# A Swin block on eight cores: the opening order of all engines written out, set-up work as steps of its own

## The chip, the cores and the metric

The kernel runs on the 8 cores of one Trainium2 chip, two dies of four cores. Each core works on two of 16 images and no core talks to another. The metric is device time in microseconds (us) of the slowest core; a change of this kernel of less than about 2% can't be told from none.

## The reference

One shifted-window transformer block on x (16 x 192 x 56 x 56, float32): a layer norm over the 192 channels, a roll by 3 in both image directions, windows of 7 x 7 = 49 tokens, attention of six heads of 32 channels with a bias table and, where a window crosses the rolled edge, a mask of -100; then projection, the residual sum, a second layer norm and an MLP (192 to 768 to 192, exact gelu) with its residual sum.

```python
qkv = (xw @ qkv_w.T + qkv_b)                        # xw: the normed, rolled windows
attn = softmax(einsum(q * SCALE, k) + rpb + mask)
x = shortcut + roll_back(einsum(attn, v) @ proj_w.T + proj_b)
x = x + gelu(_ln(x, norm2_g, norm2_b) @ fc1_w.T + fc1_b) @ fc2_w.T + fc2_b
```

## The kernel before

**Tiling.** A core's two images are cut into 8 turns; a turn is one row of 8 windows in both images, 392 tokens each. Channels 0 to 127 of each image and channels 128 to 191 of both images together make three tiles of 128 x 392. Every weight and every activation that meets in a product is split into two float16 parts, a high half (written by ACT) and a low half (the rest, written by DVE). So a turn's product of 128 outputs takes five products of 128 x 392 for each image.

**A turn on the engines.** DVE takes statistics of the tokens (`statistics_1`, `deviation_1`), POOL makes the inverse deviation and normalises (`inverse_1`, `normalise_1`; for turn 0 DVE and ACT normalise), PE transposes to channels (`to_channels_1`), ACT and DVE write the two halves (`normed_hi_1`, `normed_lo_1`), PE makes queries, keys and values (`queries_keys`; `queries_keys_45` for heads 4 and 5; `values`), ACT and DVE write their halves. PE makes scores in six steps; for each of six tiles DVE adds the bias table (`biased`) and takes row maxima, POOL subtracts them, ACT takes the exponent, DVE sums and inverts, POOL multiplies (`normalise`). PE transposes the probabilities (`turn_probs`, eight steps, copied by ACT and DVE) and applies them (`attend`), then projects. POOL has added the projection bias to the residual (`shortcut`) before DVE adds the product (`projected`). The second norm goes the same way (`to_tokens_2` to `normed_lo_2`), then `hidden` (PE), `activate` (ACT, gelu and its high half), `hidden_lo` (POOL), `contract` (PE), `contracted` (DVE) and the store.

**What sets the order.** Each engine runs one list of steps (step, index, turn) in strict order and waits at semaphores. `plan()` makes the four lists before the program is built: a list scheduler with a length for each step, needs between steps (`NEEDS`), ranks, and the eight PSUM banks dealt out tile by tile (`BANK`, `BEFORE`: `wait_bank`, line 480, waits until the last tile of a bank has been read). Where the planner expects PE to be idle before a tile it puts zero products (`WARM`; line 489, 82 in all) ahead of it.

**Set-up.** Weights arrive as float32 and are split by the kernel: `qkv_weights_hi`/`_lo` (lines 839, 1039), `fc1_weights_hi`/`_lo` (846, 1027, with the projection's weights in them), `fc2_weights_hi`/`_lo` (854, 1035). They are no steps of the planner: each is called at the end of some step's function. `fc1_weights_hi` runs on ACT behind `queries_keys_45_hi` 1 of turn 0, `fc1_weights_lo` on DVE behind `row_maxima` 1 of turn 0, `fc2_weights_hi` behind `exponent` 1, `fc2_weights_lo` behind `projected` 2. The biases of qkv (6 groups of 128 columns) and of fc1 (6 groups) get the layer norm's own bias through the weights by float32 products of one column (`biases`, line 606), two for each group: all six of qkv ahead of the first `queries_keys`, the six of fc1 ahead of `scores` 2 of turn 0. The bias tables of the softmax are built on POOL: two kinds (plain, and with the mask of the last turn) of three head pairs each. The host sends each mask once; SP loads it three times (line 556, line 563), and `softmax_biases` (line 1285) adds the table in place, one instruction for each head pair.

**Loads.** SP issues half of turn 0's tokens, the identity, qkv weights, the table, three plain masks, turn 1's tokens, the late weights (line 559), turn 0's channels, fc2's weights (line 561), three late masks and the channels of turns 1 and 2 (line 537), in this order. ACT issues the other half of turn 0's tokens, the vectors, qkv weights and, behind `normed_hi_1` 2 of a turn, the tokens of the next turn but one.

## Time and profile before

| | us |
|---|---|
| median of two runs | 413.76 (412.26 to 415.26) |
| the profiled execution | 414.45 |
| its slowest core (core 1), first to last instruction | 412.7 |
| the other cores | 407.8 to 412.1 |

| engine, of the slowest core | busy us | share |
|---|---|---|
| PE (TensorE, products and transposes) | 385.9 | 94% |
| DVE (VectorE) | 284.7 | 69% |
| POOL (GpSimd) | 275.7 | 67% |
| ACT (ScalarE) | 272.5 | 66% |

The shares are averages over the span; the page's slices show the first quarter less full than the rest. "Granted clock" is the share of TensorE's full speed (2.4 GHz) that the throttle granted: 1.00 or 0.50, and a mean between them where a stretch holds both. A name such as ACTq or SPq is the part of an engine that issues. L489 is line 489 of the kernel.

### The profile page before, as it was taken

How to read it: one execution, taken by the hardware profiler on the slowest of the kernel's cores; microseconds unless marked ns; L12 is line 12 of the kernel's file. 1: busy time of each engine (PE TensorE's matmuls, PEld its weight loads, DVE VectorE, ACT ScalarE, POOL GpSimd, SP SyncE). 2: the span in 40 equal slices, each digit the busy share in tenths (PEclk: the TensorE clock that was granted, in tenths of full speed). 3: DMA queues.
4: the chain of work that ended last, by engine and by line, in shares of the span. 5: the costliest groups of instructions: out<-in, count | busy, mean ns of one | idle time of the engine just before them, and what ended most of it. 6: DMA issues, size and time to landing. Idle time of an engine off the chain costs nothing.

```text
span 412.7 us, 14281 instructions; the slowest of 8 cores (407.8 to 412.7 us)
## 1 busy us (share of the span) xinstructions
PE 385.9 (94%) x5572; PEld 259.6 (63%) x5572; DVE 284.7 (69%) x813; ACT 272.5 (66%) x580; POOL 275.7 (67%) x346
## 2 busy tenths in 40 slices
PE   6895979887899999999999999999999999999996
PEld 2664645656556865686668666766686657665553
DVE  5354477799785799579958994898289918846601
ACT  1521513545788868886888689768977796687490
POOL 7339049346639974898499849984984399457491
PEclk9568759898999999999999999999999999999999
DMA  7970100001000112010301130003000300010001
GB/s 212 264 237 2 58 3 3 3 2 55 6 2 3 62 49 71 3 59 7 117 3 29 36 118 2 6 3 118 0 4 4 118 2 4 2 60 2 29 32 60
DMA packets 5682, 19.09 MB, mean 46 GB/s; under 512 B 766, under 2 KB 2174, under 8 KB 5616
## 3 DMA queue, kind: packets, MB, share of 16 engines
q1 hardware_dynamic: 4544, 13.85, 10.4%
q10 hardware_dynamic: 1072, 4.32, 3.5%
q8 instruction: 46, 0.75, 0.8%
q14 instruction: 20, 0.16, 0.1%
HBM read 13.35 MB, written 4.82 MB: 44 GB/s over the span
## 4 chain that ended last, share of the span: by engine, by line
PE 78%; POOL 5%; DVE 4%; DMA 4%; issue 3%; SPq 3%; ACT 2%; ACTq 0%; DVEq 0%; POOLq 0%
PE ps L594 27%; PE ps L813 18%; PE ps L590 6%; PE ps L703 5%; PE ps L602 5%; DMA xs<-in_x_win 4%; PE ps L757 4%; PE ps L643 4%; PE ps L489 4%; PE ps L738 4%; POOL h_lo L1357 2%; PE ps L632 1%; POOL xs L1349 1%; POOL xtok L1328 1%; PE ps L633 1%
## 5 line engine op out<-in xcount | busy, mean ns | idle before, releaser
L1357 POOL TENSOR_TENSOR h_lo<-gelu,h_hi 128x392 f16<-128x392 f32 x96 | 88.9, 929 | 22.8 <-ACT h_hi L969 21.0
L1373 POOL TENSOR_TENSOR probs<-expd,row_inv 128x392 f32<-128x392 f32 x48 | 39.3, 844 | 43.1 <-DVE row_inv L1235 43.1
L969 ACT ACTIVATE gelu<-ps,bias 128x392 f32<-128x392 f32 x96 | 59.2, 616 | 4.2 <-PE ps L594 4.2
L1349 POOL TENSOR_TENSOR xs<-xs,vec 128x784 f32<-128x784 f32 (+1 forms) x32 | 36.6, 1167 | 37.6 <-DMA xs<-in_x_win 37.6
L969 ACT ACTIVATE h_hi<-ps,bias 128x392 f16<-128x392 f32 x96 | 59.6, 621 | 0.0
L813 PE MATMUL ps<-h_hi,w_hi 128*128 128x392 f16 (+1 forms) x192 | 48.2, 335 | 0.8 <-issue 0.5
L813 PE MATMUL ps<-h_hi,w_lo 128*128 128x392 f16 (+1 forms) x192 | 47.5, 329 | 0.0
L813 PE MATMUL ps<-h_lo,w_hi 128*128 128x392 f16 (+1 forms) x192 | 47.5, 329 | 0.0
L1364 POOL TENSOR_TENSOR logits<-logits,row_max 128x392 f32<-128x392 f32 x48 | 39.5, 842 | 6.4 <-DVE row_max L1222 6.3
L1080 DVE BATCH_NORM_STATS2 stats<-ps 98x6 f32<-98x192 f32 x64 | 18.7, 351 | 34.2 <-PE ps L633 34.1
L880 ACT ACTIVATE x_tok<-ps,shift,rstd 98x192 f32<-98x192 f32 x60 | 25.8, 511 | 17.1 <-POOL shift L1301 16.7
L1298 POOL TENSOR_TENSOR rstd<-var,power_sb 98x4 f32<-98x4 f32 (+1 forms) x25 | 29.8, 1191 | 10.8 <-DVE less L1091 10.8
L928 ACT ACTIVATE q_full<-ps,bias 128x392 f16<-128x392 f32 x16 | 9.4, 588 | 40.1 <-PE ps L594 40.1
L594 PE MATMUL ps<-x2a_hi,wa_hi 128*128 128x392 f16 x96 | 31.7, 331 | 0.4 <-DVE o L1128 0.3
L594 PE MATMUL ps<-x,wb_lo 128*128 128x392 f16 x96 | 31.6, 329 | 0.0
L594 PE MATMUL ps<-x2a_lo,wa_hi 128*128 128x392 f16 x96 | 31.6, 329 | 0.0
L594 PE MATMUL ps<-x,wb_hi 128*128 128x392 f16 x96 | 31.6, 329 | 0.0
L594 PE MATMUL ps<-x2a_hi,wa_lo 128*128 128x392 f16 x96 | 31.6, 329 | 0.0
L889 ACT COPY turned<-ps 64x294 f32<-64x294 f32 x64 | 21.2, 402 | 15.4 <-PE ps L738 15.4
L1116 DVE COPY turned<-ps 64x294 f32<-64x294 f32 x64 | 26.7, 465 | 5.8 <-PE ps L738 4.5
L703 PEld LDWEIGHTS ps<-k_hi,q_full 32*49 32x49 f16 x1536 | 21.9, 100 | 12.5 <-issue 10.4
L1230 DVE TENSOR_REDUCE row_sum<-expd 128x8 f32<-128x392 f32 x48 | 24.7, 541 | 6.8 <-ACT expd L977 6.5
(148 smaller groups left out, 1054.6 us busy)
## 6 DMA issues: line engine op xcount, KB each, us to landing
xs<-in_x_win SPq DMA_DIRECT2D x8, 588.0 KB, 4.0
out_dram<-xs SPq DMA_DIRECT2D x7, 588.0 KB, 2.9
xtok<-in_x_tok ACTq DMA_DIRECT2D x6, 588.0 KB
score_bias<-in_mask SPq DMA_DIRECT2D x6, 196.0 KB, 12.7
xtok<-in_x_tok SPq DMA_DIRECT2D x1, 588.0 KB
out_dram<-xs SPq DMA_DIRECT2D x3, 196.0 KB, 1.9
stage<-in_w_fc SPq DMA_DIRECT2D x1, 576.0 KB, 17.0
stage_a<-in_w_a SPq DMA_DIRECT2D x1, 480.0 KB, 12.4
```

The costliest lines, as they stand in the source:

```text
L590: nc.tensor.matmul(d, a, w[:, cols], start=start, stop=stop))
L594: nc.tensor.matmul(d, w[:, cols], a, start=start, stop=stop))
L703: return nc.tensor.matmul(bank("s", n, t)[rows, win], q_full[tile][r, q_part, win], k[tile][r, win], start=product == 0, stop=product == 2 ...
L813: last = nc.tensor.matmul(dst[side(par) if part == 2 else slice(0, CA), 0:T], w2[:, cols], hh[par][:, j, :], start=j == 0 and n == 0, stop ...
L880: act.activation(x2_tok[0:TG, g, cols], bank("yt", g, u)[0:TG, cols], ID, bias=shift2[0:TG, i:i + 1], scale=rstd2[0:TG, i:i + 1]).then_inc ...
L969: act.activation(tile, bank("f", i, m)[:, 0:T], ACT.Gelu, bias=bias[:, BF1 + j:BF1 + j + 1], scale=1.0 / W_SCALE).then_inc(done, 1)
L1116: dve.tensor_copy(turned[par][NP:2 * NP, g, :, 1], by_head(bank("pt", i, u)[NP:2 * NP])).then_inc(pt_second, 1)
L1298: pool.tensor_tensor(rstd[0:TG, cols], var[0:TG, cols], power_sb[0:TG, cols], ALU.pow).then_inc(chain, 1)
L1349: return pool.tensor_tensor(x1, x1, vec[:, col:col + 1].unsqueeze(2).to_broadcast(list(x1.shape)), ALU.add)
L1357: pool.tensor_tensor(h_lo[par][:, j, :], gelu[:, i % HT, :], h_hi[par][:, j, :], ALU.subtract).then_inc(low_done, 1)
L1364: pool.tensor_tensor(rows, rows, row_max[:, n, :].unsqueeze(2) .to_broadcast([128, NW, N]), ALU.subtract).then_inc(s_shifted, 1)
L1373: pool.tensor_tensor(probs[:, par, p].rearrange("p g b n -> p (g b) n")[:, :, 0:N], expd[:, n % PH, :].rearrange("p (w n) -> p w n", n=N), ...
```

## The change

1. The twelve pieces of set-up work become steps of the lists: the qkv weights in four parts (query and key columns first, value columns later, of the two channel parts each), fc1 in two, the projection's weights apart from fc1's, fc2 in two halves, the two table sums, the bias sums. Each has its own semaphore, and the steps that need a piece wait for it. The planner still knows nothing of them: they are in `ONCE`, and `plan()` gives its old lists and banks.
2. A table `OPENING` holds the first steps of all four engines, 116 on PE, 111 on ACT, 177 on DVE and 82 on POOL; `opened_by_hand` puts it ahead of the planner's list, from which these steps are taken out. `OPENING_WARM` replaces the zero products of 18 tiles: 34 in all, where 7 of the planner's stay besides.
3. The bias products of qkv come in two parts: groups 0 and 1 ahead of the first `queries_keys`, groups 2 to 5 at the start of `queries_keys_45` 0, in the bank of the next tile.
4. Each mask is loaded once, and the table sum reads it for all three head pairs, the one in place last.

```diff
+OPENING = {
+    "pe": [
+        ("to_channels_1", 0, 0), ("to_channels_1", 1, 0), ("to_channels_1", 2, 0),
+        ("queries_keys", 0, 0), ("queries_keys", 1, 0), ("values", 0, 0), ("values", 1, 0),
+        ("queries_keys_45", 0, 0), ("scores", 0, 0), ("scores", 1, 0), ("queries_keys_45", 1, 0),
+        ("to_channels_1", 0, 1), ("to_channels_1", 1, 1), ("to_channels_1", 2, 1),
+        ("scores", 2, 0), ("scores", 3, 0), ("scores", 4, 0), ("scores", 5, 0),
+        ("queries_keys", 0, 1), ("queries_keys_45", 0, 1), ("queries_keys", 1, 1),
+        ("queries_keys_45", 1, 1), ("scores", 0, 1), ("scores", 1, 1), ("turn_probs", 0, 0),
...
+    "act": [
+        ("normalise_1", 2, 0), ("normalise_1", 3, 0), ("qkv_weights_hi", 0, 0),
+        ("qkv_weights_hi", 1, 0), ("qkv_weights_hi", 2, 0), ("qkv_weights_hi", 3, 0),
+        ("normed_hi_1", 0, 0), ("normed_hi_1", 1, 0), ("normed_hi_1", 2, 0),
+        ("fc1_weights_hi", 0, 0), ("fc1_weights_hi", 1, 0), ("queries_keys_hi", 0, 0),
+        ("proj_weights_hi", 0, 0), ("queries_keys_hi", 1, 0), ("queries_keys_hi", 2, 0),
+        ("queries_keys_hi", 3, 0), ("fc2_weights_hi", 0, 0), ("values_act", 0, 0),
...
+    "dve": [
...
+        ("qkv_weights_lo", 2, 0), ("normed_lo_1", 0, 0), ("statistics_1", 0, 1),
+        ("statistics_1", 1, 1), ("statistics_1", 2, 1), ("normed_lo_1", 1, 0),
+        ("normed_lo_1", 2, 0), ("qkv_biases_out", 0, 0), ("qkv_weights_lo", 3, 0),
+        ("statistics_1", 3, 1), ("deviation_1", 0, 1), ("fc1_weights_lo", 0, 0),
+        ("fc1_weights_lo", 1, 0), ("queries_keys_lo", 0, 0), ("queries_keys_lo", 1, 0),
+        ("queries_keys_lo", 2, 0), ("values_dve", 0, 0), ("statistics_1", 0, 2),
+        ("statistics_1", 1, 2), ("statistics_1", 2, 2), ("queries_keys_lo", 3, 0),
+        ("values_dve", 1, 0), ("statistics_1", 3, 2), ("proj_weights_lo", 0, 0),
+        ("qkv_biases_out", 1, 0), ("fc2_weights_lo", 0, 0), ("biased", 0, 0),
+        ("queries_keys_45_lo", 0, 0), ("row_maxima", 0, 0), ("queries_keys_45_lo", 1, 0),
+        ("biased", 1, 0), ("deviation_1", 0, 2), ("row_maxima", 1, 0), ("normed_lo_1", 0, 1),
+        ("row_sums", 0, 0), ("normed_lo_1", 1, 1), ("inverse_sums", 0, 0), ("normed_lo_1", 2, 1),
...
+    "pool": [
+        ("inverse_1", 0, 0), ("sum_tables", 0, 0), ("inverse_1", 0, 1), ("normalise_1", 0, 1),
+        ("normalise_1", 1, 1), ("normalise_1", 2, 1), ("normalise_1", 3, 1), ("shortcut", 0, 0),
+        ("shortcut", 1, 0), ("subtract_max", 0, 0), ("subtract_max", 1, 0), ("inverse_1", 0, 2),
+        ("normalise_1", 0, 2), ("normalise_1", 1, 2), ("subtract_max", 2, 0), ("normalise", 0, 0),
+        ("subtract_max", 3, 0), ("normalise", 1, 0), ("subtract_max", 4, 0), ("normalise", 2, 0),
+        ("subtract_max", 5, 0), ("shortcut", 0, 1), ("normalise", 3, 0), ("normalise", 4, 0),
...
+        ("add_fc2_bias", 0, 0), ("subtract_max", 5, 1), ("normalise", 3, 1),
+        ("sum_late_tables", 0, 0), ("normalise", 4, 1), ("normalise", 5, 1),
+        ("add_fc2_bias", 1, 0), ("inverse_1", 0, 3), ("normalise_1", 0, 3), ("hidden_lo", 0, 0),
...
+OPENING_WARM = {("qk", 0, 0): 4, ("s", 2, 0): 0, ("pt", 0, 0): 1, ("pt", 3, 0): 1, ("pt", 4, 0):
+    1, ("pt", 5, 0): 1, ("pt", 6, 0): 4, ("o", 0, 0): 1, ("pj", 0, 0): 3, ("yt", 2, 0): 3, ("v",
+    2, 1): 2, ("s", 0, 1): 5, ("pt", 0, 1): 2, ("pt", 2, 1): 1, ("pt", 4, 1): 0, ("nt", 0, 2): 1,
+    ("nt", 1, 2): 2, ("ql", 0, 2): 2}
+
+def opened_by_hand(order, warm):
+    for engine, first in OPENING.items():
+        order[engine] = first + [step for step in order[engine] if step not in first]
+    warm.update(OPENING_WARM)
...
-            for p in range(PH):
-                sp.dma_start(score_bias[:, 0, p, :], mask[:, 0]).then_inc(bias_table_in, 16)
+            sp.dma_start(score_bias[:, 0, 0, :], mask[:, 0]).then_inc(bias_table_in, 16)
...
-                    biases(bank(*BIAS_TILE)[:, T:], OQ, BF1, BETA1)
-                    pe.wait_ge(qkv_ready, 1)
+                    biases(bank(*BIAS_TILE)[:, T:], OQ, range(2), BETA1, qkv_bias_full)
...
+                if t == 0:
+                    pe.wait_ge(qkv_ready, 2)
+                if t == 0 and i == 0:
+                    wait_bank("ql", 1, 0)
+                    biases(bank("ql", 1, 0)[:, T:], OQ, range(2, BF1), BETA1, qkv_bias_full)
+                if t == 0 and i == 1:
+                    pe.wait_ge(qkv_bias_ready, 2)
...
+                for p in reversed(range(PH)):
+                    last = pool.tensor_tensor(windows(score_bias[:, kind, p, :]),
+                                              windows(score_bias[:, kind, 0, :]),
+                                              rpb_sb[:, N * p:N * p + N].unsqueeze(1)
                                               .to_broadcast([128, NW, N]), ALU.add)
```

## Rows read from the trace of the kernel before

**Rows 1.** Stretches: start:end, length, busy us of each engine (instructions), granted clock, DMA share, GB/s.

```profile
0.00:34.00 34.00, 27.98 (x232) 19.61 (x234) 17.40 (x67) 10.06 (x18) 17.95 (x24) 0.75 0.77 216
34.00:115.00 81.00, 64.95 (x1032) 45.90 (x1027) 58.82 (x163) 35.79 (x79) 44.08 (x63) 0.85 0.06 17
80.00:100.00 20.00, 14.70 (x202) 11.79 (x203) 19.17 (x55) 8.99 (x21) 8.91 (x13) 0.93 0.01 2
115.00:400.00 285.00, 283.65 (x4248) 188.81 (x4242) 206.74 (x582) 224.07 (x479) 210.14 (x257) 1.00 0.10 34
```

**Rows 2.** Chain of waits that ended last: start, length, what it was.

```profile
5.81 0.89 SPq L559
11.78 17.60 DMA xs<-in_x_win
35.98 3.89 POOL xtok L1328 x8
42.20 6.87 PE ps L489 x30
52.60 0.84 issue
53.44 1.95 PE ps L703 x128
63.85 1.82 PE ps L602 x20
```

**Rows 3.** Instructions of POOL in order of time: start, length, what, [idle before <-releaser].

```profile
29.45 4.54 POOL L1349 TENSOR_TENSOR xs<-xs,vec 128x784 f32<-128x784 f32 x4 [2.93 <-DMA xs<-in_x_win]
...
39.83 1.64 POOL L1364 TENSOR_TENSOR logits<-logits,row_max 128x392 f32<-128x392 f32 x2
...
66.91 2.75 POOL L1292 TENSOR_TENSOR score_bias<-score_bias,rpb_sb 128x392 f32<-128x392 f32 x3
```

**Rows 4.** Instructions of DVE in order of time.

```profile
16.12 1.04 DVE L1163 TENSOR_TENSOR xna_lo<-ps,xna_hi 128x392 f16<-128x392 f32 x2
...
23.22 2.17 DVE L1065 BATCH_NORM_STATS2 stats<-xtok 98x6 f32<-98x192 f32 x8
...
46.39 1.02 DVE L1024 SCALAR_TENSOR_TENSOR wa_lo<-stage_a,gain,wa_hi 128x768 f16<-128x768 f32 x1 [10.73 <-ACT wa_hi L851]
...
51.59 1.02 DVE L1230 TENSOR_REDUCE row_sum<-expd 128x8 f32<-128x392 f32 x2
...
90.67 1.35 DVE L1024 SCALAR_TENSOR_TENSOR w_lo<-stage,w_hi 128x1152 f16<-128x1152 f32 x1
```

**Rows 5.** Instructions of PE in order of time.

```profile
16.83 0.42 PE L610 MATMUL ps<-vec,stage_a 128*128 128x1 f32 x2
...
22.83 0.51 PE L594 MATMUL ps<-xna_hi,wa_hi 128*128 128x392 f16 x1
...
33.24 0.21 PE L703 MATMUL ps<-k_hi,q_full 32*49 32x49 f16 x4
...
57.85 0.48 PE L594 MATMUL ps<-xna_hi,wa_hi 128*128 128x392 f16 x1
...
65.61 4.15 PE L489 MATMUL ps<-zeros 128*128 128x392 f16 x24
...
73.38 1.90 PE L738 MATMUL ps<-ident_sb,probs 113*128 113x113 f32 x9
...
115.12 0.34 PE L594 MATMUL ps<-x2a_hi,wa_hi 128*128 128x392 f16 x1
```

**Rows 6.** Shorter stretches, columns as in rows 1.

```profile
50.00:52.00 2.00, 2.00 (x15) 1.90 (x14) 1.94 (x4) 0.00 (x0) 0.00 (x0) 1.00 0.00 0
52.00:54.00 2.00, 1.16 (x56) 1.09 (x60) 2.00 (x8) 0.00 (x0) 1.20 (x2) 0.68 0.00 0
54.00:58.00 4.00, 2.16 (x160) 1.92 (x150) 2.15 (x8) 0.00 (x0) 1.28 (x2) 0.50 0.02 4
```

**Rows 7.** DMA issues by line: transfer, issuing queue, count, KB each, us to landing.

```profile
stage_b<-in_w_b SPq DMA_DIRECT2D x1, 480.0 KB, 14.0
```

More of the change, by code:

```diff
@@ L243, in plan @@
         for step in STEPS:
-            for i in range(STEPS[step][1]):
+            for i in range(0 if step in ONCE else STEPS[step][1]):
                 waiting.setdefault((engine_of(step, i, s), step), []).append((step, i, s))
@@ L257, in ready @@
         for need in needs:
[L258 removed]
+            if need[0] in ONCE or not 0 <= need[2] < PAIRS:
                 continue
@@ L473, in swin_block @@
         order, BANK, BEFORE, _, _, WARM = plan()
+        opened_by_hand(order, WARM)
         BIAS_TILE = next(tile for tile in BANK
@@ L561, in _ @@
             sp.dma_start(stage_2[:, :], w_fc2).then_inc(fc2_in, 16)
-            for p in range(PH):
-                sp.dma_start(score_bias[:, 1, p, :], mask[:, 1]).then_inc(late_table_in, 16)
+            sp.dma_start(score_bias[:, 1, 0, :], mask[:, 1]).then_inc(late_table_in, 16)
             for s in range(1, X_TILES):
@@ L604, in weights_still_64, with biases @@
                 return last
-            def biases(dst, col, count, beta):
-                for n in range(count):
+            def biases(dst, col, groups, beta, full):
+                for n in groups:
                     cols = slice(col + 128 * n, col + 128 * n + 128)
@@ L614, in biases @@
                                             start=False, stop=True)
-                last.then_inc(bias_full, 1)
+                last.then_inc(full, 1)
             def warm_up(count):
@@ L717, in scores @@
                         pe.wait_ge(late_in, 32)
-                        biases(bank("s", first, t)[:, T:], OF1, HT, BETA2)
+                        biases(bank("s", first, t)[:, T:], OF1, range(HT), BETA2, fc1_bias_full)
                     if i == 2:
@@ L788, in hidden @@
                     wait_bank("f", n, m)
+                if m == 0 and i == 0:
+                    pe.wait_ge(fc1_ready, 2)
                 if i == 0:
@@ L1025, in weights_lo @@
                                                  ALU.mult, ALU.subtract)
-            def fc1_weights_lo():
-                for part, (hi, lo, stage) in enumerate(((wa_hi, wa_lo, stage_a),
-                                                        (wb_hi, wb_lo, stage_b))):
-                    dve.wait_ge(fc1_hi, 2 * part + 2)
-                    weights_lo(hi, lo, stage, slice(OF1, OPJ), gain[:, 2 + part:3 + part])
-                    last = weights_lo(hi, lo, stage, slice(OPJ, NWT), W_SCALE)
-                last.then_inc(fc1_ready, 1)
@@ L1035, in fc2_weights_lo @@
-            def fc2_weights_lo():
-                dve.wait_ge(fc2_hi, 1)
-                weights_lo(w2_hi, w2_lo, stage_2, slice(0, HT * C), W_SCALE).then_inc(fc2_ready, 1)
-            def qkv_weights_lo():
-                for part, (hi, lo, stage) in enumerate(((wa_hi, wa_lo, stage_a),
-                                                        (wb_hi, wb_lo, stage_b))):
-                    dve.wait_ge(qkv_hi, part + 1)
-                    last = weights_lo(hi, lo, stage, slice(0, OF1), gain[:, part:part + 1])
-                last.then_inc(qkv_ready, 1)
@@ L1046, in biased_by, with fc1_weights_lo, proj_weights_lo @@
-            def biased_by(src, lo, hi, scale):
+            halves = ((wa_hi, wa_lo, stage_a), (wb_hi, wb_lo, stage_b))
+            def fc1_weights_lo(t, part):
+                dve.wait_ge(fc1_hi, part + 1)
+                weights_lo(*halves[part], slice(OF1, OPJ), gain[:, 2 + part:3 + part]
+                           ).then_inc(fc1_ready, 1)
+            def proj_weights_lo(t, i):
+                dve.wait_ge(proj_hi, 2)
+                for part in range(2):
+                    last = weights_lo(*halves[part], slice(OPJ, NWT), W_SCALE)
+                last.then_inc(proj_ready, 1)
@@ new lines, in fc2_weights_lo, with qkv_weights_lo, qkv_biases_out @@
+            def fc2_weights_lo(t, i):
+                dve.wait_ge(fc2_hi, i + 1)
+                weights_lo(w2_hi, w2_lo, stage_2, fc2_part(i), W_SCALE).then_inc(fc2_ready, 1)
+            def qkv_weights_lo(t, i):
+                dve.wait_ge(qkv_hi, i + 1)
+                weights_lo(*halves[i % 2], qkv_part(i), gain[:, i % 2:i % 2 + 1]
+                           ).then_inc(qkv_ready, 1)
+            def qkv_biases_out(t, i):
+                dve.wait_ge(qkv_bias_full, i + 1)
+                lo, hi = ((0, 2), (2, BF1))[i]
+                biased_by(bank(*(BIAS_TILE, ("ql", 1, 0))[i])[:, T + lo:], lo, hi, QKV_SCALE,
+                          qkv_bias_ready)
@@ L1048, in biased_by, with fc1_biases_out @@
+            def fc1_biases_out(t, i):
+                dve.wait_ge(fc1_bias_full, 1)
+                dve.wait_ge(s_full, 8)
+                biased_by(bank("s", 2, 0)[:, T:], BF1, BF1 + HT, 1.0, fc1_bias_ready)
+            def biased_by(src, lo, hi, scale, ready):
                 given = vec[:, BIAS_IN + lo:BIAS_IN + hi]
@@ L1214, in biased @@
                                          ALU.add).then_inc(s_biased, 1)
-                if t == 0 and n == 2:
-                    dve.wait_ge(bias_full, 2)
-                    biased_by(bank("s", n, t)[:, T:], BF1, BF1 + HT, 1.0)
             def row_maxima(t, n):
```

254 lines of the change are left out of this document (189 added, 65 removed), and 20 rows, old and new, of the table OPENING.

## Prediction

> **What bounds the kernel now.** I began with the stretches of the span [rows 1]. From 115 to 400 us PE is busy 283.65 of 285.00 us at granted clock 1.00: nothing there is to be had from another order of the same instructions. From 34 to 115 no engine is full (PE 64.95 of 81, DVE 58.82), only DVE comes near it from 80 to 100 us (19.17 of 20.00). The diff touches only this opening. So the question is by how much the first `hidden` product of turn 0, at 115.12 us [rows 5], comes earlier; what follows it is PE work of about the same amount.
>
> Second, the chain of waits up to 60 us [rows 2]. The reader should see three things that are not work of the chain: 17.60 us that end on an x_win load, 3.89 us of normalising turn 1 on POOL behind it, and 6.87 us of zero products on PE. POOL's queue explains the first two [rows 3]: it does the shortcut sums of turns 0, 1 and 2 before it touches the statistics of turn 1, and the load for turn 2 ends only at 29.4; the first scores are done at 33.45 [rows 5], and their row maxima are subtracted only at 39.83. DVE's queue explains the third [rows 4]: it waits 10.73 us for ACT's piece of the fc1 weights, which ACT reaches only behind the exponents that POOL delayed; row sums of turn 0 and the low halves of turn 1's normed input stand behind that wait, until 51.59. PE's list [rows 5] shows what follows: 30 zero products and 12 products for the fc1 biases fill the hole, and turn 1's first q/k product comes at 57.85.
>
> **The change part by part**, on the profiled execution (414.45 us; its slowest core spans 412.7, 1.7 lie around it; the median of the two runs, 413.76, is 0.7 below it).
>
> *First q/k products.* Only 2 of 6 bias groups stay ahead of them. The six take from 16.83 to 22.83 [rows 5], 1.0 each: 18.8 after two. Four zero products follow; 20 products of that width take 6.3 us behind 22.83, so 1.25 for four: 20.1. The other gate is DVE: it now does three statistics of turn 1 (1.6; eight instructions of such kind take 2.17 [rows 4], three steps are six) between the low halves, which ended at 17.2 [rows 4]. The token load that they read has no landing of its own in the trace. It is issued before the late weights, which land at 5.81 + 14.0 = 19.8 [rows 2, 7], and two mask loads of 196 KB less stand ahead of both, 1.9 us at the 216 GB/s of this stretch [rows 1]. Bounds for the delay: 1.6 (landed already) and 3.0; both leave the low halves ready by 20.3. I take 20.2: 2.6 earlier than now.
>
> *Up to the first scores.* From the first q/k product to the end of the first two score steps (33.24 + 0.21 = 33.45 [rows 5]) it is 10.6 us now. Into this stretch come four bias groups (0.59 each by fc1's set, which runs from 49.07, where the zero products end, to 52.60 for six [rows 2]: 2.4) and one 64-column product set (0.9; 1.82 for two [rows 2]). 20.2 + 10.6 + 2.4 + 0.9 = 34.1, 0.65 later than now. ACT's new fc1 pieces, which wait for the 19.8 landing at the latest, end by 21.7, as the first q/k tile is done (21.9): hidden. The fc2 piece stands behind all four q/k tiles in ACT's queue (27); its load is the next but one behind the late weights, 1164 KB more, 5.5 us at the 216 GB/s, so it is there by 25.3: hidden. If all these loads came 3 us later, those 3 us would show. DVE's earlier set-up (fc1 1.9, projection 0.6, half of fc2 0.7, turn 2's statistics 2.2) fills its idle time; added up from 20.2 it is free at about 33.2, just ahead of the scores. The turn 2 tokens must have landed by 28. Bounds: nothing, or 2 us, as the last opening load ends at 29.4 [rows 2]. I take nothing, since ACT issues that load right behind turn 0's normed input.
>
> *Scores to the low halves of turn 1.* POOL has now done the table sum, the statistics and normalisation of turn 1 (5.8 us) and one shortcut (2.3) by about 30, and nothing holds the subtraction. DVE needs, up to the last low half: nine instructions of about 0.52 (1.02 for two row sums [rows 4]), one of 1.17, one deviation of 1.2, one reciprocal of 0.15: 7.2. 34.1 + 7.2 = 41.3 instead of 51.6. The wait of 10.73 is gone, since its weights were done by 24.
>
> *PE to turn 1's q/k.* 34.1 + 0.9 (second 64-column set) + 2.2 (transposes of turn 1, as at 40.01 to 42.20 now) + 3.5 (the fc1 bias products, 49.07 to 52.60) + four score steps at 0.97 (1.95 for two [rows 2]) = 44.6, instead of 57.85; the low halves at 41.3 are no longer late. What clock this runs at is the open price. In the rows the granted clock falls from 1.00 to 0.68 and then 0.50 right behind the 3.5 us of bias products, in which PE was busy 2.00 of 2.00 [rows 6], and stays there over 54 to 58. I take it so again, with bounds of full clock (5 us less: 2 on the scores, 3 on the q/k products) and of half clock for longer (below).
>
> By the Trainium skill ("TensorE: Matmul & The Clock Gate", section "What's actually happening") the throttled state is the default and a busy PE releases it; by that sentence a PE busy 2.00 of 2.00 would keep the full clock behind the bias products, and the result would be 391. The rows show the clock falling behind just that stretch, and the sum goes by them.
>
> *Turn 1's q/k to the first transposed probabilities.* 57.85 to 65.61 is 7.75 [rows 5]: 52.35. Then 24 zero products (4.15) become 5 (0.85), then two score steps (1.3): 54.5, against 73.38. POOL must have normalised three tiles by then: now the tokens of turn 2 and the second table sum (2.75 at 66.91 [rows 3]) stand ahead of them. In the new order ten POOL instructions of 0.82 and 3.8 of turn 2's statistics and half normalisation lead from the first subtraction (35.5) there: 47.5. Late by nothing; next in line is DVE's copy of the transposes.
>
> *To the end of the projection sums.* 73.38 to 90.67 [rows 4, 5] is 17.3: attention of turn 0 and the projection, with the same order in the main. 71.8.
>
> *To `hidden`.* 90.67 to 115.12 is 24.45; fc2's low half (1.35 [rows 4]) leaves it: 23.1, so 94.9. POOL's late table sum (2.75) now stands in this stretch, ahead of the last normalised tiles of turn 1, while turn 3's statistics and normalisation (5.9) move behind them; I count the pair at nothing, bounds +2.75 and -3.
>
> *Against DVE's load.* DVE was busy 58.8 us between 34 and 115 [rows 1]. 2.5 of fc1, 0.7 of fc2 and 2.2 of statistics move ahead of that: 53.4 remain in 61 us, 88%. That is above its average of 73% now, below the 96% of its fullest 20 us. A queue that full adds waits: I add 2, so `hidden` at about 97, 18 earlier. 414.45 - 18 = 396.4; at the median's distance **396**.
>
> The mask loads (two fewer of 196 KB for each table) and SP's queue, four issues shorter, are counted in the loads above. The late masks follow every load of the chain except x_win of turns 1 and 2, whose sums no longer lead it. POOL's three table sums stay three instructions of the same size. PE's 82 planned zero products become 41; on the chain they cost what is counted above, elsewhere they filled waits.
>
> **The rivals.**
> *DVE becomes the bound of the opening.* For it: 88% needed. If DVE only reaches 75% from 34 us on, about today's average, 53.4 / 0.75 = 71 us, `hidden` at 105, gain 10; at 70%, 110, gain 5. Time 404 to 409, about 406, mostly no change. Against it: the idle time in its queue now ends mostly on the two waits that go. 0.18.
> *The clock stays low: slower.* PE has, by its list at full clock, about 38 us of work between the first scores and `hidden`: ten score steps 4.5, fc1 biases 3.5, two q/k sets 10.4, transposed probabilities and attention of two turns 9.2, values 3.3, projection 2.7, other transposes 4.8. With half the zero products gone it could run at 0.50 throughout, as it did from 54 to 58: 77 us from 34, to 111, plus some 13 of waits in which PE has no input: 124, 9 later than now, 423. It decides from about two thirds of that work at half clock; a third costs 10 at most and ends at 405. Against it: from 80 to 100 us, with waits of 1 to 2 us in PE's list, it still averages 0.93 [rows 1]. 0.05.
> *The order does not bind.* PSUM banks are still dealt out by the planner in its old order, so a step put earlier may wait for the same last reader as before, and the opening falls back to today's milestones except for the bias products and masks: 2 to 4 us, 411. Against it: the waits that go are waits for data and for places in a queue, not for a bank [rows 2 to 4]. 0.07.
> *More than forecast.* Full clock behind the bias products and the last tiles 3 us earlier: 386 to 388. 0.08.
>
> **How the numbers follow.** Forecast (389 to 403) 0.62, rivals 0.18, 0.05, 0.07, 0.08 as above. 396 is the time of the likeliest case. Of its range, low: the clock bound and the table pair, 396 - 8 = 388, rounded to 387. High: the loads 3 late, DVE at 75%: 408. That leaves out the slow clock, the unbinding order and the very best, less than 2 in 10. About 2% (8 us) is what can be told from no change here. Faster: the forecast, the better case, and a third of the DVE rival: 0.77. Same: the rest of the DVE rival and the unbinding order: 0.18. Slower: the clock, 0.05.
>
> **What would show it.** Right: first q/k product at 20 to 21; first scores done near 34, no earlier than now; no DVE wait over 3 us for ACT's weights; POOL's first subtraction within 2 us of the row maxima; turn 1's q/k near 45; `hidden` at 93 to 100; then 297 to 298 us as before. Wrong: a granted clock of 0.50 over most of 45 to 95; DVE above 95% there with `hidden` beyond 103; a new wait of several us for tokens or fc2 weights on DVE or ACT before the first scores; or gaps on PE after `hidden`, where POOL now mixes turn 3's normalisation with the low halves of the gelu.

## Result, and the profile after

| | us |
|---|---|
| changed kernel, median | 394.66 |
| kernel before, runs beside it | 414.62 |
| ratio | 0.951 (95% interval 0.948 to 0.954) |
| the profiled execution | 394.66 |
| its slowest core (core 0), first to last instruction | 392.9 |

The change makes the kernel 20 us faster; the forecast was 396, in a range of 387 to 408. The profiled executions compare as 414.45 to 394.66. The first `hidden` product of turn 0 comes at 94.32 us instead of 115.12, which is 20.8 earlier; from there to the end the span takes 298.6 us instead of 297.6, 1.0 more. So the time came from the opening alone, as the diff suggests. These are steps of the slowest core; by the medians of the eight cores `hidden` comes at 90.5 instead of 112.9. Some executions fall into a slower state, in which cores of one die show a lower granted clock; the ratios leave these out, and of experiment 5 this leaves a single execution.

Stretches of the changed kernel (start:end, length, busy us of PE, PEld, DVE, ACT and POOL with their instructions, granted clock, DMA share, GB/s), which answer to [rows 1]:

```profile
0.00:34.00 34.00, 26.26 (x176) 16.78 (x180) 23.48 (x81) 13.60 (x27) 20.10 (x29) 0.84 0.66 193
34.00:94.30 60.30, 54.27 (x1063) 38.59 (x1052) 53.99 (x153) 32.65 (x74) 39.20 (x50) 0.89 0.07 23
60.00:80.00 20.00, 16.95 (x297) 12.78 (x286) 18.66 (x52) 10.06 (x24) 11.91 (x16) 1.00 0.01 3
94.30:380.00 285.70, 284.27 (x4241) 189.36 (x4241) 210.15 (x582) 224.08 (x478) 213.57 (x264) 1.00 0.10 34
```

From 34 us to `hidden` PE was busy 64.95 of 81 us before and is busy 54.27 of 60.30 now. So of the 20.7 us, 10.0 are idle time of PE that went (16.05 to 6.03), and 10.7 are busy time. Most of the latter are zero products: in these stretches PE is busy 17.39 us with 82 of them before and 8.84 with 37 now (the lists hold 41). DVE, 73% busy there before, is at 90%. Behind `hidden` PE is as full as it was.

The chain of waits up to 55 us, which answers to [rows 2] (start, length, what it was):

```profile
0.73 4.86 DMA xtok<-in_x_tok
...
20.65 6.41 PE ps L796 x20
...
42.25 2.21 PE ps L915 x131
44.46 1.46 issue
...
46.30 3.42 PE ps L796 x10
...
53.88 0.94 PE ps L686 x5
```

The three items that were not work of the chain are gone from it: the 17.60 us that ended on an x_win load, POOL's 3.89 of normalising, and 6.87 of zero products. What is left of zero products on this stretch is 0.94.

POOL and then DVE in order of time, for [rows 3, 4] (start, length, engine, line, operation, [idle before <-releaser]):

```profile
22.72 2.35 POOL L1524 TENSOR_TENSOR rstd<-var,power_sb 98x8 f32<-98x8 f32 x1 [6.46 <-DVE less L1322]
...
36.75 0.84 POOL L1587 TENSOR_TENSOR logits<-logits,row_max 128x392 f32<-128x392 f32 x1 [5.16 <-DVE row_max L1444]
...
85.43 2.77 POOL L1516 TENSOR_TENSOR score_bias<-score_bias,rpb_sb 128x392 f32<-128x392 f32 x3
```

```profile
22.55 1.01 DVE L1241 SCALAR_TENSOR_TENSOR wa_lo<-stage_a,gain,wa_hi 128x768 f16<-128x768 f32 x1
...
32.31 0.34 DVE L1241 SCALAR_TENSOR_TENSOR wa_lo<-stage_a,wa_hi 128x192 f16<-128x192 f32 x1
...
35.10 0.57 DVE L1436 SCALAR_TENSOR_TENSOR logits<-ps,score_bias 128x392 f32<-128x392 f32 x1 [1.24 <-PE ps L915]
...
42.14 0.52 DVE L1392 TENSOR_TENSOR xna_lo<-ps,xna_hi 128x392 f16<-128x392 f32 x1
...
71.72 1.54 DVE L1461 SCALAR_TENSOR_TENSOR xs<-ps,xs 128x392 f32<-128x392 f32 x3
```

POOL now waits for the row maxima (5.16 us) instead of being waited for: it subtracts at 36.75, where it did so at 39.83. DVE's fc1 weights are done at 24.5 with no wait ahead of them, where it had waited 10.73 us, up to 46.39.

PE in order of time, for [rows 5]:

```profile
20.65 0.49 PE L796 MATMUL ps<-xna_hi,wa_hi 128*128 128x392 f16 x1 [2.06 <-DVE xna_lo L1392]
...
46.30 0.49 PE L796 MATMUL ps<-xna_hi,wa_hi 128*128 128x392 f16 x1
...
55.80 1.03 PE L950 MATMUL ps<-ident_sb,probs 113*128 113x113 f32 x9
...
94.32 0.33 PE L796 MATMUL ps<-x2a_hi,wa_hi 128*128 128x392 f16 x1
```

Shorter stretches, for [rows 6], columns as above:

```profile
38.00:40.00 2.00, 2.00 (x14) 1.90 (x14) 1.93 (x13) 1.61 (x4) 0.20 (x1) 1.00 0.30 65
40.00:42.00 2.00, 2.00 (x10) 1.94 (x10) 1.91 (x4) 0.53 (x1) 2.00 (x2) 0.57 0.60 237
42.00:46.00 4.00, 2.54 (x188) 2.39 (x191) 3.07 (x10) 0.00 (x0) 3.25 (x8) 0.50 0.02 6
46.00:50.00 4.00, 3.99 (x29) 1.66 (x30) 3.60 (x10) 1.55 (x4) 3.29 (x5) 0.50 0.02 6
52.00:54.00 2.00, 2.00 (x18) 0.89 (x16) 2.00 (x6) 1.66 (x5) 1.81 (x2) 1.00 0.00 0
```

PE was busy without a gap from 38 to 42, with the fc1 bias products (37.78 to 42.25), and the clock fell in them, where in [rows 6] it fell behind them.

What binds the opening now is another engine. From 65.67 to 81.76 us the chain of waits runs through DVE's instructions with no other engine between them, and in the stretch from 60 to 80 above DVE is busy 18.66 of 20.00 us and PE 16.95.

### The profile page after: what moved, and what is told of

It reads as the page before. It is cut to its first block, busy times and chain, and to the rows that moved or that the text cites. A ratio compares the mean times of both kernels' runs of the same rounds, so it can differ in the third digit from the quotient of the medians.

```text
span 392.9 us, 14210 instructions; the slowest of 8 cores (386.6 to 392.9 us)
## 1 busy us (share of the span) xinstructions
PE 374.3 (95%) x5531; PEld 250.1 (64%) x5531; DVE 289.3 (74%) x818; ACT 273.1 (70%) x583; POOL 276.6 (70%) x346
## 4 chain that ended last, share of the span: by engine, by line
PE 80%; DVE 9%; POOL 4%; issue 3%; ACT 2%; DMA 1%; ACTq 0%; DVEq 0%; POOLq 0%
PE ps L796 28%; PE ps L1027 18%; PE ps L792 6%; PE ps L915 6%; PE ps L804 5%; PE ps L969 5%; PE ps L950 4%; PE ps L845 3%; POOL h_lo L1580 3%; PE ps L834 1%; DVE stats L1296 1%; DMA xtok<-in_x_tok 1%; PE ps L686 1%; DVE stats L1311 1%; PE ps L814 1%
## 5 line engine op out<-in xcount | busy, mean ns | idle before, releaser
L1587 POOL TENSOR_TENSOR logits<-logits,row_max 128x392 f32<-128x392 f32 x48 | 39.7, 842 | 11.3 <-DVE row_max L1444 11.1
L1195 ACT ACTIVATE expd<-logits 128x392 f32<-128x392 f32 x48 | 23.1, 525 | 14.3 <-POOL logits L1587 14.2
L1469 DVE SCALAR_TENSOR_TENSOR xs<-ps,xs 128x392 f32<-128x392 f32 x24 | 13.3, 555 | 21.8 <-PE ps L1027 21.1
L915 PE MATMUL ps<-k_hi,q_full 32*49 32x49 f16 x1536 | 26.3, 190 | 2.2 <-issue 2.2
## 6 DMA issues: line engine op xcount, KB each, us to landing
stage_b<-in_w_b SPq DMA_DIRECT2D x1, 480.0 KB, 12.5
```

The lines of the kernel that those rows point to most:

```text
L915: return nc.tensor.matmul(bank("s", n, t)[rows, win], q_full[tile][r, q_part, win], k[tile][r, win], start=product == 0, stop=product == 2 ...
L1587: pool.tensor_tensor(rows, rows, row_max[:, n, :].unsqueeze(2) .to_broadcast([128, NW, N]), ALU.subtract).then_inc(s_shifted, 1)
```

## Experiments

The theory after the result: the gain is the two waits that the forecast named, POOL's queue and DVE's wait for the fc1 weights, and the zero products behind them, which are lost time once the waits are gone. The rival: the gain is spread over the rest (DVE's set-up moved early, the bias products in two parts, the masks). Two kernels do one part alone on the kernel before, two more join parts; five undo one part of the changed kernel, one takes its zero products out, and two move a step of it further. A difference "from the changed kernel" is the difference of the two ratios times 414.6 us. Rows are those of each kernel's slowest core. The cores of one execution reach the same step several us apart (in the changed kernel turn 1's first q/k product at 41.34 to 46.30, `hidden` at 88.52 to 94.32), so medians of the eight cores stand beside a step where it matters.

**1. POOL's order alone, on the kernel before.** The residual's bias sums of turns 1 and 2 go behind subtractions; `behind` is a helper that moves steps of a list behind another.

```diff
+order["pool"] = behind(order["pool"], ("subtract_max", 0, 1), [("shortcut", 0, 1), ("shortcut", 1, 1)])
+order["pool"] = behind(order["pool"], ("subtract_max", 4, 1), [("shortcut", 0, 2), ("shortcut", 1, 2)])
```

> The kernel before, with POOL's shortcut sums of turns 1 and 2 moved behind the first subtractions of turn 1; nothing else changed. Theory (the two waits of the opening lie in series): the statistics and normalisation of turn 1 end some 7 us earlier, the first row maxima are subtracted near 36 instead of 39.8, ACT reaches the fc1 weights some 4 us earlier, the low halves of turn 1 are done near 47 instead of 51.6, first q/k product of turn 1 near 53.5: about 4 us less, 410. Rival (DVE's wait is made by ACT's set-up alone): no change, 414. Rival (POOL's queue was the whole loss): 10 us less or more, 404.

Measured: 408.14 us, ratio 0.984 (0.980 to 0.988), 6.7 us gained, more than expected. `hidden` came at 106.43. POOL and PE of this kernel, in order of time:

```profile
32.55 1.65 POOL L1372 TENSOR_TENSOR logits<-logits,row_max 128x392 f32<-128x392 f32 x2
45.17 1.64 POOL L1381 TENSOR_TENSOR probs<-expd,row_inv 128x392 f32<-128x392 f32 x2 [10.97 <-DVE row_inv L1243]
...
33.77 5.14 PE L497 MATMUL ps<-zeros 128*128 128x392 f16 x30
```

The first subtraction is 7.3 us earlier than in [rows 3]. But PE then runs its 30 zero products, which are in its list whether it has to wait or not, with the six bias groups behind them, and POOL next stands 10.97 us for DVE's row sums. DVE's own wait for the fc1 weights is still there, 6.20 us, and ends at 38.76 instead of 46.39.

**2. The fc1 weights alone, on the kernel before.** Their pieces go behind the normed input of turn 0 on both engines: on ACT from `queries_keys_45_hi` to `normed_hi_1`, on DVE from `row_maxima` to `normed_lo_1`.

```diff
+                if t == 0 and i == 2:
+                    fc1_weights_hi()
...
-                if t == 0 and i == 1:
-
-                    fc1_weights_hi()
...
                 if t == 0 and i == 2:
+                    fc1_weights_lo()
...
-                if t == 0 and n == 1:
-
-                    fc1_weights_lo()
```

> The kernel before, with the fc1 and projection weights split behind turn 0's normed input on ACT and DVE instead of behind the 64-column keys and the second row maxima; nothing else changed. Theory: DVE's wait of 10.7 us goes, but POOL still subtracts only at 39.8 and PE still runs its 30 zero products and the bias products up to 52.6, so turn 1's first q/k product comes 2 to 3 us earlier at most: 2 to 4 us less, 411. Rival (that wait was the loss by itself): 8 to 10 us less, 405.

Measured: ratio 0.998 (0.995 to 1.001), 0.9 us gained, which the interval does not tell from nothing; 2 to 4 were expected. DVE and PE of this kernel:

```profile
42.03 1.17 DVE L1157 TENSOR_TENSOR xn<-ps,xn 64x392 f16<-64x392 f32 x2 [4.94 <-ACT xn L913]
...
53.61 0.57 DVE L1211 SCALAR_TENSOR_TENSOR logits<-ps,score_bias 128x392 f32<-128x392 f32 x1 [6.55 <-PE ps L703]
...
42.06 6.37 PE L489 MATMUL ps<-zeros 128*128 128x392 f16 x30
```

DVE has its low halves of turn 1 done at 44.27, 7 us sooner, and then waits 6.55 us for scores that stand behind PE's zero products. The wait of 10.73 us was worth next to nothing by itself: the zero products and bias products of PE's list took its place.

**3. Both together, on the kernel before.**

> The kernel before with both of the other two edits. Theory (the waits lie in series and feed each other): more than the sum of the two, as PE's transposes of turn 1 follow at 35 to 36 and the zero products then run at the full clock: first q/k product of turn 1 near 49, 8 to 10 us less, 405. Rival (independent waits): the sum of the two single gains, about 6 us, 408. Rival (one of them hides the other): no more than the larger one.

Measured: 406.64 us, ratio 0.979 (0.973 to 0.984), 8.8 us gained; `hidden` at 102.76. The two parts alone add up to 7.6; the difference of 1.2 lies inside the interval, so that the two feed each other is not shown.

**4. Both, with two numbers of zero products changed.**

```diff
+WARM["s", 2, 0], WARM["s", 0, 1] = 0, 5
```

> The kernel before with POOL's shortcuts moved and the fc1 weights early, and with 0 instead of 30 zero products ahead of the third score step and 5 instead of 24 ahead of turn 1's scores. Theory (with the waits gone the zero products are themselves on PE's path): turn 1's q/k 5 us earlier than with the two edits alone (48.66), its scores 3 us earlier again: 5 to 8 us less than those two edits gave (0.979 of before), so 398 to 401, most of the way to the changed kernel. Rival (behind the zero products stands the same wait for DVE's low halves and the clock falls): 0 to 3 us less, 403 to 406.

Measured: 399.61 us, ratio 0.965 (0.961 to 0.968), 14.7 us gained; 5.8 of it are the zero products. The first q/k product of turn 1 comes at 45.32, no later than in the changed kernel (46.30), but `hidden` only at 100.54. By the medians the first of these steps is the same in both (43.3), and `hidden` is at 98.6 against 90.5. What still separates them lies between the two. POOL and PE of this kernel there:

```profile
50.47 3.91 POOL L1334 TENSOR_SCALAR xtok<-xtok,rstd,shift 98x192 f32<-98x192 f32 x8
54.34 2.75 POOL L1298 TENSOR_TENSOR score_bias<-score_bias,rpb_sb 128x392 f32<-128x392 f32 x3
57.05 2.45 POOL L1379 TENSOR_TENSOR probs<-expd,row_inv 128x392 f32<-128x392 f32 x3
...
59.42 1.48 PE L747 MATMUL ps<-ident_sb,probs 113*128 113x113 f32 x12
```

The tokens of turn 2 and the late table stand ahead of the first probabilities on POOL, and PE transposes these 3.6 us later than in the changed kernel (55.80). The other 2.6 us come later, up to `hidden`. By the medians 4.9 of 8.1 us are there at the first transposes (57.3 against 52.4). This is read from the traces; none of it was moved alone.

**5. The changed kernel with the planner's 82 zero products.**

```diff
-    warm.update(OPENING_WARM)
```

> The changed kernel with the planner's 82 zero products left as they were (the table of zero products is not applied), all orders as changed. Theory: 30 zero products before the third score step and 24 before the scores of turn 1 stand on PE's path again; they take 5 to 10 us and 4 us, while the clock is higher behind them: 6 to 10 us slower than the changed kernel, 401 to 405. Rival (zero products only fill waits, and hold the clock up): no slower than the changed kernel, 393 to 395.

Measured: 404.54 us, in one execution; so about 10 us are lost, without an interval. PE of this kernel, and the stretch behind 100 us:

```profile
36.50 5.14 PE L685 MATMUL ps<-zeros 128*128 128x392 f16 x30
...
56.25 4.15 PE L685 MATMUL ps<-zeros 128*128 128x392 f16 x24
...
100.00:120.00 20.00, 17.61 (x247) 10.76 (x242) 16.26 (x48) 15.47 (x32) 12.61 (x16) 1.00 0.01 2
```

The two groups hold 54 of the 82 products and 9.3 us. On this core `hidden` comes 5.8 us later (100.13), and 4 more are lost behind it, where PE is busy only 17.61 of 20 us. That holds for two cores alone: on the other six PE is busy 19.53 to 19.89 us in the same stretch, and from `hidden` to the end they take 298.1 to 299.1, no more than the changed kernel. By the medians `hidden` comes at 100.8 instead of 90.5, so the 10 us are lost ahead of it, about the length of the two groups. What holds the two cores up behind it stays open.

**6. No zero products in the lists at all.**

```diff
     warm.update(OPENING_WARM)
+    warm.clear()
```

> The changed kernel without any zero product in the lists (the 26 and 8 at the very start stay). Theory: PE's waits of 0.5 to 2 us in the opening are then empty, the granted clock falls to 0.50 in one to three more stretches between 54 and 94 us, and some of the work there is on the path: 2 to 5 us slower than the changed kernel, 397 to 400. Rival (the clock comes back by itself and the zero products only delay): 1 to 2 us faster, 393.

Measured: 395.36 us, ratio 0.955 (0.949 to 0.961): 1.8 above the changed kernel, which the intervals don't tell from nothing; 2 to 5 were expected. Two stretches:

```profile
58.00:66.00 8.00, 6.87 (x213) 5.69 (x205) 7.78 (x17) 5.46 (x13) 7.69 (x11) 0.83 0.01 4
66.00:74.00 8.00, 7.06 (x57) 5.09 (x55) 7.56 (x22) 2.08 (x6) 4.07 (x6) 0.95 0.01 3
```

The granted clock is 0.83 and 0.95 where the changed kernel has 1.00 in both; on five more cores it is 0.79 in the first stretch, on two 1.00. Still `hidden` comes at 92.33, 2 us sooner than on the changed kernel's slowest core, and by the medians at 91.1, 0.6 later. So the 41 zero products that the changed kernel keeps come with a better clock there; by the time of the whole kernel they are neither a clear gain nor a clear cost.

**7. POOL's six residual sums back ahead of turn 1's statistics.**

```diff
+    order["pool"] = behind(order["pool"], ("sum_tables", 0, 0),
+                           [("shortcut", i, s) for s in range(3) for i in range(2)])
```

> The changed kernel with POOL's shortcut sums of turns 0, 1 and 2 put back ahead of the statistics of turn 1. Theory: the load for turn 2 ends near 27 now, so POOL normalises turn 1 by 37 to 39 instead of 29.3; PE's transposes of turn 1 come 1 to 2 us later, the first subtraction 1 to 3 us later: 1 to 3 us slower than the changed kernel, 396 to 398. Rival (POOL's order is most of the gain): 8 us slower or more, 403.

Measured: 398.70 us, ratio 0.962 (0.959 to 0.964): 4.5 us slower than the changed kernel, more than expected. POOL of this kernel:

```profile
25.20 5.34 POOL L1580 TENSOR_TENSOR xs<-xs,vec 128x784 f32<-128x784 f32 x4 [2.46 <-DMA xs<-in_x_win]
30.51 1.64 POOL L1532 TENSOR_TENSOR rstd<-var,power_sb 98x8 f32<-98x8 f32 x1
...
37.59 0.84 POOL L1595 TENSOR_TENSOR logits<-logits,row_max 128x392 f32<-128x392 f32 x1
```

The subtraction itself is only 0.8 us late. What is late is turn 1, whose tokens are normalised from 32.55 to 37.62 instead of 25.45 to 29.33; its first q/k product comes at 49.71 instead of 46.30, by the medians at 48.7 instead of 43.3.

**8. The fc1 and projection weights back behind the scores.**

```diff
+    order["act"] = behind(order["act"], ("queries_keys_45_hi", 1, 0),
+                          [("fc1_weights_hi", 0, 0), ("fc1_weights_hi", 1, 0), ("proj_weights_hi", 0, 0)])
+    order["dve"] = behind(order["dve"], ("row_maxima", 1, 0),
+                          [("fc1_weights_lo", 0, 0), ("fc1_weights_lo", 1, 0), ("proj_weights_lo", 0, 0)])
```

> The changed kernel with the fc1 and projection pieces put back behind the 64-column keys on ACT and the second row maxima on DVE. Theory: ACT reaches them at 37.3, right behind those keys, so DVE waits 2 to 3 us, not 10.7, and the low halves of turn 1 come 3 to 5 us later, near 46.5, about when PE is through with the scores: 1 to 4 us slower than the changed kernel, 396 to 398.5. Rival (this piece's place is most of the gain): 8 us slower or more, 403.

Measured: 394.60 us, ratio 0.953 (0.947 to 0.959), 1.0 us above the changed kernel, not clear; 1 to 4 were expected. With the rest of the order in place the long wait doesn't come back: the longest wait of DVE for ACT's weights is 2.6 us, for the qkv weights, as in the changed kernel. Experiments 2 and 8 agree from both sides: this part is worth about 1 us, and neither interval tells that from nothing.

**9. Each mask loaded three times again.**

```diff
-            sp.dma_start(score_bias[:, 0, 0, :], mask[:, 0]).then_inc(bias_table_in, 16)
+            for p in range(PH):
+                sp.dma_start(score_bias[:, 0, p, :], mask[:, 0]).then_inc(bias_table_in, 16)
...
```

> The changed kernel with each mask loaded three times again and summed in place. Theory: 392 KB more stand ahead of turn 1's tokens, the late weights and the channels, 1.5 to 1.9 us at the rate of the opening; DVE's statistics ahead of the first q/k product begin as much later at most: 0 to 2 us slower than the changed kernel, 395 to 396.5. Rival (the loads bound the opening): 4 us slower or more, 398.5.

Measured: 394.08 us, ratio 0.951 (0.948 to 0.954), no difference. Nor do the late weights follow the mask loads: their last piece lands 11.1 us behind its issue here, 12.5 in the changed kernel and 14.0 in [rows 7], and by all cores 10.8 to 14.7, 10.8 to 13.6 and 10.9 to 15.6.

**10. All six qkv bias groups ahead of the first q/k product again.**

```diff
-                    biases(bank(*BIAS_TILE)[:, T:], OQ, range(2), BETA1, qkv_bias_full)
+                    biases(bank(*BIAS_TILE)[:, T:], OQ, range(BF1), BETA1, qkv_bias_full)
...
-                    biases(bank("ql", 1, 0)[:, T:], OQ, range(2, BF1), BETA1, qkv_bias_full)
```

> The changed kernel with all six groups of the qkv bias products ahead of the first q/k product again. Theory: PE waits 2 us there for DVE's low halves, so the four groups cost 1 us or less ahead of the q/k products and give back 2.4 us ahead of the 64-column products, where DVE is as late as PE: no change beyond 1 us either way, 393.5 to 395.5. Rival (the split is worth what it moves): 2 to 4 us slower, 397 to 398.5.

Measured: 393.86 us, ratio 0.951 (0.948 to 0.953), no difference, though the first q/k product comes only at 24.70 here, 4 us later than in the changed kernel (by the medians 22.2 against 20.1). Turn 1's q/k products start at 46.55 (46.30 there) and the first transposed probabilities at 55.59 (55.80): the lead at the first step is not kept by these later ones, and the split in two parts is worth nothing that can be told.

**11. Turn 1's statistics behind the last low half of turn 0.** This frees the gate that PE waits 2.06 us for at 20.65.

```diff
+    order["dve"] = behind(order["dve"], ("normed_lo_1", 2, 0),
+                          [("qkv_biases_out", 0, 0), ("qkv_weights_lo", 3, 0)]
+                          + [("statistics_1", g, 1) for g in range(4)])
```

> The changed kernel with DVE's statistics of turn 1 behind the last low half of turn 0 instead of between the low halves. Theory: PE's wait of 2.06 us at 18.6 goes down to about 0.5; DVE, which is full from there to the scores, has the same work, so the first scores come 0 to 1.2 us earlier: 393.5 to 394.7. Rival (that wait is on the path in full): 2 us faster, 392.6.

Measured: 395.40 us, ratio 0.951 (0.947 to 0.956), no difference; my theory's gain did not show. PE of this kernel, and one stretch:

```profile
18.31 0.33 PE L805 MATMUL ps<-xna_hi,wa_hi 128*128 128x392 f16 x1
...
31.77 0.54 PE L813 MATMUL ps<-xna_hi,wa_hi 128*64 128x392 f16 x2 [1.91 <-issue]
...
35.97 0.58 PE L823 MATMUL ps<-vec,stage_b 64*128 64x1 f32 x2
...
45.61 0.48 PE L805 MATMUL ps<-xna_hi,wa_hi 128*128 128x392 f16 x1
...
34.00:42.00 8.00, 8.00 (x71) 7.82 (x74) 5.62 (x20) 3.05 (x7) 5.23 (x8) 0.50 0.23 76
```

The first q/k product comes 2.3 us sooner and at full clock, and PE is through with the first scores at 29.86, 5 us sooner. Turn 1's q/k products are only 0.7 sooner. Two things lie between. First PE stands 1.91 us ahead of the second 64-column set. That step waits for DVE's second qkv bias sums, which end at 31.56, behind a weight piece of DVE that took 2.24 us beside a sum of POOL (the last section shows it) instead of 0.34. The profile of this core names no releaser for the wait; on cores 0 and 2, where it is 2.0, it names these bias sums, and on cores 3 and 7, where the piece took 0.73 and 0.75, there is no such wait. Then the clock is at 0.50 when the transposes and the fc1 bias products start, and these twelve pairs of products take 6.1 us instead of 4.5. So a lead of 5 us was given back at a wait and at half clock, and by the medians turn 1's q/k products come at 45.4, 2.2 later than in the changed kernel.

**12. The fc1 bias products in PE's gap ahead of the first q/k product.**

```diff
+    warm["qk", 0, 0] = 0
+    order["dve"] = behind(order["dve"], ("statistics_1", 3, 1), [("qkv_biases_out", 0, 0), ("fc1_biases_out", 0, 0)])
...
                     biases(bank(*BIAS_TILE)[:, T:], OQ, range(2), BETA1, qkv_bias_full)
+                    pe.wait_ge(late_in, 32)
+                    biases(bank(*BIAS_TILE)[:, T + BF1:], OF1, range(HT), BETA2, fc1_bias_full)
...
```

> The changed kernel with the six fc1 bias groups moved from the third score step into PE's wait ahead of the first q/k product (behind the two qkv groups, in the same bank; the four zero products there left out). Theory: the wait of 2.06 us and the zero products (0.84) take most of their 3 to 4 us, so the first q/k product comes 0.5 to 1.5 us later; the score steps 2 to 5 follow the transposes at once, 4.4 us earlier, and with no bias products ahead of them at the full clock; turn 1's q/k then wait for the low halves at about 43.5: 2 to 3 us less than the changed kernel, 392. Rival (DVE is the bound from the scores on): no change, 394.7. Rival (the q/k products are delayed in full): 2 us slower.

Measured: 396.93 us, ratio 0.959 (0.956 to 0.961), 3.2 us slower than the changed kernel: my theory (a gain) fell. Two stretches and PE of this kernel:

```profile
16.00:20.00 4.00, 4.00 (x18) 3.60 (x15) 3.78 (x12) 1.51 (x2) 0.00 (x0) 0.50 1.01 317
20.00:24.00 4.00, 4.00 (x17) 3.88 (x17) 0.00 (x0) 0.00 (x0) 0.00 (x0) 0.50 0.86 241
...
24.32 0.58 PE L823 MATMUL ps<-vec,stage_b 64*128 64x1 f32 x2
24.84 0.51 PE L805 MATMUL ps<-xna_hi,wa_hi 128*128 128x392 f16 x1
...
47.60 0.49 PE L805 MATMUL ps<-xna_hi,wa_hi 128*128 128x392 f16 x1
```

I had priced the six groups at 3 to 4 us. In the gap all eight ran at half clock, 16.79 to 24.90, 1.0 each (the clock stood at 0.50 from 12 us on), and the first q/k product came 4.2 us later. The work saved behind the first scores (4.5 us) didn't make turn 1's q/k products earlier: they came 1.3 later, by the medians 2.7.

No experiment beat the changed kernel by more than the measurement tells.

## Why the forecast came out

| step, us from the start | before | forecast | measured |
|---|---|---|---|
| first q/k product | 22.83 | 20.2 | 20.65 |
| first scores done | 33.45 | 34.1 | 34.89 |
| low halves of turn 1 done | 51.6 | 41.3 | 42.66 |
| turn 1's first q/k product | 57.85 | 44.6 | 46.30 |
| first transposed probabilities | 73.38 | 54.5 | 55.80 |
| projection sums done | 90.67 | 71.8 | 73.26 |
| first `hidden` product | 115.12 | 94.9, with 2 for DVE 97 | 94.32 |
| from there to the end | 297.6 | 297 to 298 | 298.6 |

**The result held, and the mechanism in the main.** The first scores came a little later than before, as forecast, and the gain opens behind them, where POOL no longer holds the subtraction. DVE was to be 88% busy and is 90%, with no wait over 1.3 us between the first scores and `hidden`. The clock fell to 0.50, over 42 to 50, as the sum had taken it from [rows 6], though it fell in the fc1 bias products and not behind them. The Trainium skill ("TensorE: Matmul & The Clock Gate", section "What's actually happening") has a busy PE release the throttle. Here PE was busy 2.00 of 2.00 in 38 to 40 and in 40 to 42 and the clock went from 1.00 to 0.57 and 0.50. The trace does not agree with that reading, and the result by it, 391, is not what was measured.

**Terms that were mis-sized.** Turn 1's q/k products were 1.7 us late. The terms: the first scores 0.8 late; the second 64-column set 1.8 (34.83 to 36.60) instead of 0.9, because the clock was at 0.50 there already, behind the four qkv bias groups, a fall that the forecast did not have; the transposes 1.2 instead of 2.2; the fc1 bias products 4.5 instead of 3.5, since the clock fell in them and not behind them; and the four score steps 4.05 instead of 3.9, of which 1.46 is idle time of PE whose releaser the profile doesn't name. That lateness stays to the projection sums (1.5). These are steps of core 0, the slowest: on the other seven turn 1's q/k products start at 41.34 to 44.71, and on five of them the clock did not fall behind the four qkv groups. Then the last stretch, to `hidden`, took 21.1 us instead of 23.1, or 25.1 with the 2 us that I had added for a full DVE queue. That allowance was not needed at the place where it was put, although DVE carries part of the chain there. The table sum of POOL (2.77 at 85.43), whose bounds were +2.75 and -3, showed no wait of PE for POOL there. So the errors cancelled, 2.7 us early at `hidden` and 1.0 of it lost behind, which leaves 394.66 for a forecast of 396.4. That they did, and that the forecast came within 2 us, is luck: the cores of this one execution lie 5.8 us apart at `hidden`.

**What the prediction gave the wrong weight.** It named three items of the chain and put the third, zero products and all, down to DVE's wait for the fc1 weights. This step of its mechanism was wrong: that wait is worth about 1 us (experiments 2 and 8). POOL's order, which the first two items rest on, is worth 6.7 us alone and 4.5 when undone. The zero products were a cost of their own and not only a filling of the hole: they stay in the list when the wait goes. They cost 5.8 us in experiment 4 and about 10 in experiment 5, and the prediction counted 3.3 of them (24 that become 5) as a step on the way and took the other 30 for filling. And the first q/k product, 2.6 us earlier in the prediction by the split of the bias products and the mask loads, is worth nothing that can be told: later, by 4 us on the slowest core and 2.2 by the medians, it cost nothing (10), and earlier, by 2.3 and 1.1, it gained nothing (11). The prediction itself gave these 2.6 us back up to the first scores.

**What adds up.** POOL's order, the fc1 weights and two numbers of zero products give 14.7 of the 20.4 us that the interval's ratio stands for. The other 5.7 belong to the rest of the written order; traces place it between 45 us and `hidden`, more than half of it ahead of the first transposed probabilities, where POOL's queue holds turn 2's tokens and the late table. No run moved these alone, so which step carries it stays open.

**Rivals.** DVE as a bound at 70 to 75% didn't come: it reached 90%. At that share it is the bound of a part of the opening, from 65.67 to 81.76 us. The clock stayed at 1.00 from 52 us to `hidden`, so the slow rival didn't come either. Banks dealt out by the old plan did not show either. The 1.46 us lie inside the last of the four score steps, ahead of its last 15 products, where the program waits for no bank; the kernel before has such a gap in the same step (1.84 us), and its cause stays open.

## What to carry to other kernels

A wait of 10 us in a queue says what came last there, not what it is worth: look what stands behind it on the other engines, above all work that runs whether it is needed or not, and expect that to be the next bound. When waits leave a strict order, recount the filler products that were planned for them, since they turn from filler into cost. Move a queue that feeds the next turn (here POOL's tokens) ahead of one that only feeds a later sum. And read a step on all cores before you price it: which core is the slowest changes from run to run, and a difference of 2 us between two slowest cores can be the other way by the medians, as in experiment 11.

## What the runs showed of the hardware

A bias group, products of one column in float32, takes 0.62 us at full clock and 1.03 at half (experiment 12). On the changed kernel's slowest core the clock fell from 1.00 (30 to 32) over 0.86 to 0.50 (34 to 36) behind the four qkv groups, and again in the six of fc1, though PE was busy 2.00 of 2.00 us in each of these stretches. That it would fall behind four groups, too, I had not expected. It did so on cores 0 to 2; on the other five it stayed at 1.00 up to 36 us and fell only in or behind the six of fc1.

DVE and POOL can hold each other up. In experiment 11 the same weight piece that took 0.34 us in the changed kernel (at 32.31, POOL idle) took 2.24 beside a residual sum of POOL and ended with it; of the seven other cores five show 2.24 to 2.27, and two, where it started 0.5 us ahead of the end of POOL's sums, 0.73 and 0.75:

```profile
28.77 2.24 DVE L1250 SCALAR_TENSOR_TENSOR wa_lo<-stage_a,wa_hi 128x192 f16<-128x192 f32 x1
...
28.51 2.29 POOL L1581 TENSOR_TENSOR xs<-xs,vec 128x784 f32<-128x784 f32 x2
```

The other way round, POOL's power step took 2.35 us at 22.72, beside two weight pieces of DVE, and 1.66 at 40.60 beside reductions and low halves. The Trainium skill ("SBUF — State Buffer", section "SBUF: two separate sides") says that a DVE instruction with two SBUF inputs and a GpSimd instruction that reads SBUF exclude each other, and the later one blocks until the earlier is through. The weight pieces read two SBUF tensors and POOL's sums read SBUF, and the rows agree with that; here DVE stood through two sums of POOL in a row (1.49 and 0.84 us), until 0.2 us behind the second. No run tried it apart. The changed kernel has it too, on cores 2 and 7 (2.28 and 2.24), and PE waits 0.9 us behind it on core 7.
